# Row normalisation of a vision tower on GpSimd instead of VectorE, with new tables of the order of work

**Profile.** The page is one execution under the profiler, slowest core; times in us unless marked ns, Lnnn a source line. Parts: engine busy times, 40 slices in busy tenths (PEclk is TensorE's granted clock), DMA queues, the critical chain, the costliest instruction groups (busy, mean ns, idle before and its releaser), DMA issues. The chain is left out here.

```text
span 994.5 us, 26933 instructions; the slowest of 8 cores (982.3 to 994.5 us)
## 1 busy us (share of the span) xinstructions
PE 854.5 (86%) x10357; PEld 659.7 (66%) x10357; DVE 841.6 (85%) x3223; ACT 464.9 (47%) x1074; POOL 313.4 (32%) x480
## 2 busy tenths in 40 slices
PE   4789999999989988567577887796999999999898
PEld 3567766667666665355455554465787888888897
DVE  3558899999999965489979899998999999999972
ACT  0126666777667756454444543453425242433210
POOL 1013333323333333305646633243222322322210
PEclk9779999999999978786788887697999999999868
DMA  8354463344543330420000000000000000000000
GB/s 249 54 97 87 95 87 52 51 55 75 70 55 52 51 51 2 128 96 2 4 11 10 5 5 4 1 5 27 3 18 4 18 4 14 3 14 3 11 2 8
DMA packets 43804, 39.36 MB, mean 40 GB/s; under 512 B 4830, under 2 KB 42297, under 8 KB 43356
## 3 DMA queue, kind: packets, MB, share of 16 engines
q1 hardware_dynamic: 43676, 37.64, 20.1%
HBM read 16.23 MB, written 1.63 MB: 18 GB/s over the span
## 5 line engine op out<-in xcount | busy, mean ns | idle before, releaser
L565 DVE TENSOR_REDUCE negmax<-S 99x2 f32<-99x394 f32 x256 | 132.8, 560 | 27.2 <-PE S L311 25.5
L443 ACT ACTIVATE probs<-ST 99x396 f32<-99x396 f32 x256 | 114.2, 498 | 58.6 <-PE ST L322 56.3
L1568 PE MATMUL f_IN<-f_zT,f_wd 128*128 128x256 f32 (+1 forms) x448 | 110.9, 400 | 2.4 <-PEq L723 2.3
L1153 DVE MATCH_REPLACE8 f_act<-a_top,f_act 128x198 f32<-128x198 f32 (+1 forms) x312 | 104.3, 341 | 0.0
L1568 PEld LDWEIGHTS f_IN<-f_zT,f_wd 128*128 128x128 f32 x448 | 87.2, 215 | 25.0 <-issue 10.9
L1600 PE MATMUL f_OT<-f_wu,f_act 128*128 128x128 f32 (+1 forms) x832 | 100.3, 284 | 0.6 <-issue 0.6
L1600 PEld LDWEIGHTS f_OT<-f_wu,f_act 128*128 128x128 f32 (+1 forms) x832 | 99.6, 196 | 1.4 <-issue 0.8
L1147 DVE MAX8 a_top<-f_act 128x8 f32<-128x198 f32 (+1 forms) x312 | 85.0, 343 | 9.9 <-issue 7.9
L1647 ACT ACTIVATE f_act<-f_IN 128x512 f32<-128x512 f32 (+1 forms) x112 | 61.8, 552 | 60.8 <-PE f_IN L1568 60.5
L311 PE MATMUL S<-ks,qs 96*99 96x198 bf16 x512 | 77.4, 263 | 8.8 <-DVE negmax L565 4.0
L1582 PEld LDWEIGHTS f_AA<-f_hotp,f_hot 64*128 64x128 bf16 x4800 | 64.5, 95 | 28.6 <-issue 26.7
(11 more groups left out here) (203 smaller groups left out, 1755.2 us busy)
## 6 DMA issues: line engine op xcount, KB each, us to landing
qs<-parts SPq DMA_DIRECT2D x96, 99.0 KB, 3.5
ks<-parts SPq DMA_DIRECT2D x96, 99.0 KB, 4.6
xbuf<-x_in SPq DMA_DIRECT2D x8, 588.0 KB, 11.1
wts<-layer_in SPq DMA_DIRECT2D x4, 772.0 KB, 4.8
f_wd<-wdown_in SPq DMA_DIRECT2D x1, 2048.0 KB, 12.2
f_wu<-wup_in SPq DMA_DIRECT2D x1, 2048.0 KB, 16.8
f_hx<-tokens SPq DMA_DIRECT2D x6, 128.0 KB, 2.1
f_hr<-tokens SPq DMA_DIRECT2D x6, 128.0 KB, 2.5
```

Source lines behind the costliest of these rows:

```text
L443: A.activation(probs[:, p, hh].rearrange("p k w -> p (k w)"), ST[:, hh, 0:2 * W], ACT.Exp, scale=float(HD) ** -0.5).then_inc(st_taken, 1)
L565: V.tensor_reduce(negmax[:, j, :, 2 * p + hh], S[:, hh, 0:2 * W].rearrange("p (q k) -> p q k", q=2)[:, :, 0:TOK], axis=AX.X, op=ALU.max, n ...
L1153: mr = V.match_replace(left[0:rows[t], par, t, :], top[0:rows[t], t, 8 * r:8 * r + 8], src[0:rows[t], t, :], 0.0)
L1568: mm = nc.tensor.matmul(IN[k % 2][:, m * step:m * step + step], wd[:, 2 * k + m, :], zT[:, par].rearrange("p (c t) -> p c t", c=2)[:, :, 0 ...
```

**Old kernel.**

| | us |
|---|---|
| median of 3 runs | 999.91 (999.14 to 1001.36) |
| profiled execution, its own time | 996.26 |
| its span, slowest core | 994.5 |
| spans of the 8 cores | 982.3 to 994.5 |

**Task.**

```python
def layernorm(x, w, b):
    mu = jnp.mean(x, axis=-1, keepdims=True)
    var = jnp.mean(jnp.square(x - mu), axis=-1, keepdims=True)
    return (x - mu) * jax.lax.rsqrt(var + EPS) * w + b
...
for i in range(DEPTH):                       # 4
    y = layernorm(h, ln1_w[i], ln1_b[i])
    qkv = (y @ qkv_w[i] + qkv_b[i]).reshape(B, NTOK, 3, HEADS, hd)
    ...
    attn = jax.nn.softmax(jnp.einsum('bhnd,bhmd->bhnm', q, k) * scale, axis=-1)
    o = jnp.einsum('bhnm,bhmd->bhnd', attn, v)
    o = o.transpose(0, 2, 1, 3).reshape(B, NTOK, DIM)
    h = h + (o @ proj_w[i] + proj_b[i])
    y = layernorm(h, ln2_w[i], ln2_b[i])
    y = jax.nn.gelu(y @ fc1_w[i] + fc1_b[i], approximate=False)
    h = h + (y @ fc2_w[i] + fc2_b[i])
```

**Change tried.** The four instructions of `norm1` and `norm2` are taken out of VectorE's program and put into GpSimd's, with the same operation and the same tiles. GpSimd now waits for its own `rstd`, and for the transposes of the round before to have read z. VectorE, ahead of writing new means, waits until z of the round before is made. All tables of the order are replaced by new ones, those of TensorE, ScalarE, VectorE, GpSimd and the DMA queue; the new `nudge` arguments are empty dictionaries and shift nothing. The normalisation at the tower's end (`norm3`) stays on VectorE.

```diff
@@ -63,26 +63,31 @@
 TWO_ONES = float(np.array([0x3F803F80], np.uint32).view(np.float32)[0])
 SLOTS = 4 * PAIR
 PERIOD = 32
-DELAY = {0: 0.144, 1: 0.16, 2: 0.227, 3: 0.249, 4: 0.204, 5: 0.174, 6: 0.036, 7: 0.068, 8: 0.008, 9: -0.011, 10: -0.045, 11: 0.01, 12: -0.104, 13: -0.117, 14: -0.218, 15: -0.278}
+DELAY = {0: 0.155, 1: 0.048, 2: 0.099, 3: 0.097, 4: 0.118, 5: 0.207, 6: 0.167, 7: 0.125, 8: 0.107, 9: 0.115, 10: 0.053, 11: 0.012, 12: -0.002, 13: -0.067, 14: -0.125, 15: 0.006}
 
 LATER = (('stats2', 0), ('norm2', 0), ('rstd2', 0), ('add', 1), ('ln2', 0), ('f1', 0), ('f1', 1), ('f2', 0))
 LEAD = 7
 RING = 3
-PE_AT = [(-15.506, 'ln1', 0), (-14.641, 'q', 0), (-13.864, 'k', 0), (-11.124, 'v', 0), (-1.362, 'max', 0), (0.714, 'max', 1), (2.634, 'attend', 0), (3.711, 'attend', 1), (6.064, 'turn', 0), (6.513, 'attend', 2), (7.047, 'attend', 3), (7.568, 'turn', 1), (7.829, 'oT', 0), (8.172, 'proj', 0), (11.547, 'ln2', 0), (11.918, 'f1', 0), (11.999, 'f1', 1), (13.255, 'f2', 0)]
-ACT_AT = [(-15.018, 'ln1', 0), (-14.421, 'high', 0), (-12.733, 'high', 1), (-1.204, 'max', 0), (1.311, 'max', 1), (4.789, 'oraw', 0), (7.099, 'oraw', 1), (7.587, 'oT', 0), (11.621, 'ln2', 0), (12.124, 'f1', 0), (12.224, 'f1', 1)]
-DVE_AT = [(-17.667, 'stats1', 0), (-15.863, 'norm1', 0), (-12.631, 'split', 0), (-12.487, 'split', 1), (-11.593, 'v', 0), (6.492, 'o', 0), (7.837, 'o', 1), (8.498, 'proj', 0), (8.935, 'stats2', 0), (11.075, 'norm2', 0), (12.691, 'f2', 0)]
-POOL_AT = [(-15.771, 'rstd1', 0), (-2.77, 'max', 0), (3.772, 'max', 1), (10.462, 'add', 0), (11.984, 'rstd2', 0), (12.142, 'add', 1)]
...
+PE_AT = [(-16.605, 'ln1', 0), (-14.934, 'q', 0), (-13.898, 'k', 0), (-12.71, 'v', 0), (-1.782, 'max', 0), (1.678, 'max', 1), (2.728, 'attend', 0), (4.365, 'attend', 1), (5.611, 'turn', 0), (6.442, 'attend', 2), (6.689, 'attend', 3), (7.003, 'turn', 1), (7.913, 'oT', 0), (8.665, 'proj', 0), (11.123, 'ln2', 0), (11.634, 'f1', 0), (12.229, 'f1', 1), (12.657, 'f2', 0)]
+ACT_AT = [(-15.321, 'ln1', 0), (-14.953, 'high', 0), (-12.871, 'high', 1), (-1.204, 'max', 0), (0.961, 'max', 1), (4.657, 'oraw', 0), (8.458, 'oraw', 1), (8.533, 'oT', 0), (11.669, 'ln2', 0), (12.253, 'f1', 0), (12.325, 'f1', 1)]
+DVE_AT = [(-18.118, 'stats1', 0), (-13.573, 'split', 0), (-12.819, 'split', 1), (-12.61, 'v', 0), (6.556, 'o', 0), (7.695, 'o', 1), (8.446, 'proj', 0), (8.481, 'stats2', 0), (13.354, 'f2', 0)]
+POOL_AT = [(-16.604, 'rstd1', 0), (-14.23, 'norm1', 0), (-2.789, 'max', 0), (2.157, 'max', 1), (6.158, 'add', 0), (10.463, 'rstd2', 0), (11.91, 'norm2', 0), (13.024, 'add', 1)]
+PE_AHEAD = [0.197, 0.581, -0.164, 0.431, 0.44, -0.08, -0.186, 0.469]
+PE_HEADS = [0.922, 0.536, 0.683, -0.105, -0.508, -0.127, -0.356, -0.577]
...
+DVE_AHEAD = [0.111, -0.353, 0.32, 0.734, 0.621, 0.222, 0.291, 0.314]
...
+DVE_FIRST = [(-18.795, 'emb', 0)]
+DVE_LAST = [(14.439, 'stats3', 0), (15.737, 'norm3', 0)]
+POOL_LAST = [(13.576, 'rstd3', 0)]
+SP_LAST = [(15.992, 'cls', 0)]
+SP_FIRST = [(-21.759, 'load', 0)]
...
+SP_AT = [(-36.289, 'stack', 0), (-23.282, 'max', 0), (-22.595, 'max', 1)]
 
 
 def build_tower(nc, ctx, B, DEPTH, x_in, base_in, convw_in, layer_in, ident_in, normw_in, cls_in, attw_in,
...
@@ -515,6 +521,7 @@
             def aggregate(n, norm):
 
                 upto(dve, stats_done[norm], 2 * PAIR * (n + 1))
+                upto(dve, z_done[norm], number(n, 0))
                 for j in range(PAIR):
                     for c in range(2):
                         agg = V.bn_aggr(mv[:, norm, j, c, :], stats[:, norm, j, c, :])
...
@@ -631,10 +638,6 @@
                         taken(dve, "proj", m, a)
                         statistics(m, 1, a)
                         aggregate(m, 1)
-                    elif what == "norm1":
-                        normalise(m, 0, a)
-                    elif what == "norm2":
-                        normalise(m, 1, a)
                     elif what == "split":
                         split(m, a)
                     elif what == "v":
@@ -656,6 +659,17 @@
                 P.tensor_scalar(rstd[:, norm], mv[:, norm, :, :, 1], EPS, None, ALU.add).then_inc(veps_done[norm], 1)
                 upto(pool, veps_done[norm], n + 1)
                 P.tensor_tensor(rstd[:, norm], rstd[:, norm], neghalf[:], ALU.pow).then_inc(rstd_done[norm], 1)
+
+            def normalise(n, norm):
+
+                if n:
+                    ready(pool, ("ln1", "ln2")[norm], n - 1, 0)
+                upto(pool, rstd_done[norm], n + 1)
+                for j in range(PAIR):
+                    for c in range(2):
+                        zz = P.tensor_scalar(z[:, norm, j, c, :], h[:, img(n) + j, c, :], mv[:, norm, j, c, 0:1],
+                                             rstd[:, norm, j, c:c + 1], ALU.subtract, ALU.mult)
+                    zz.then_inc(z_done[norm], 1)
 
             def add_bias(n, norm):
 
@@ -687,11 +701,15 @@
             pool.wait_ge(pool_filled, 2)
             P.memset(vaug[:, :, :, :, :, 0:HD + 1], 1.0).then_inc(filled, 1)
             P.memset(vaug[:, :, :, :, :, HD + 1:32], 0.0).then_inc(filled, 1)
-            for what, m, a in walk(POOL_AT, (), POOL_LAST):
+            for what, m, a in walk(POOL_AT, (), POOL_LAST, nudge=POOL_NUDGE):
                     if what == "rstd3":
                         deviations(m + NG, 0)
                     elif what == "rstd1":
                         deviations(m, 0)
+                    elif what == "norm1":
+                        normalise(m, 0)
+                    elif what == "norm2":
+                        normalise(m, 1)
                     elif what == "rstd2":
                         deviations(m, 1)
                     elif what == "add":
```

More of the change, by code:

```diff
@@ L73 @@
-DVE_AT = [(-17.667, 'stats1', 0), (-15.863, 'norm1', 0), (-12.631, 'split', 0), (-12.487, 'split', 1), (-11.593, 'v', 0), (6.492, 'o', 0), (7.837, 'o', 1), (8.498, 'proj', 0), (8.935, 'stats2', 0), (11.075, 'norm2', 0), (12.691, 'f2', 0)]
-POOL_AT = [(-15.771, 'rstd1', 0), (-2.77, 'max', 0), (3.772, 'max', 1), (10.462, 'add', 0), (11.984, 'rstd2', 0), (12.142, 'add', 1)]
-PE_AHEAD = [0.032, -0.499, -0.033, 0.94, 0.905, 0.383, 0.262, -0.225]
-PE_HEADS = [0.324, 0.191, -0.429, -0.255, -0.311, 0.526, 0.195, -0.505]
@@ new lines @@
+PE_AHEAD = [0.197, 0.581, -0.164, 0.431, 0.44, -0.08, -0.186, 0.469]
+PE_HEADS = [0.922, 0.536, 0.683, -0.105, -0.508, -0.127, -0.356, -0.577]
+ACT_HEADS = [0.87, -0.08, 0.411, 0.374, 0.601, -0.071, -0.023, -0.367]
+DVE_AHEAD = [0.111, -0.353, 0.32, 0.734, 0.621, 0.222, 0.291, 0.314]
+PE_FIRST = [(-19.826, 'emb', 0)]
+DVE_FIRST = [(-18.795, 'emb', 0)]
[3 more added lines that the diff above has]
+SP_FIRST = [(-21.759, 'load', 0)]
@@ L88, in build_tower @@
+PE_NUDGE = {}
+ACT_NUDGE = {}
+DVE_NUDGE = {}
+POOL_NUDGE = {}
+SP_NUDGE = {}
+SP_AT = [(-36.289, 'stack', 0), (-23.282, 'max', 0), (-22.595, 'max', 1)]
 def build_tower(nc, ctx, B, DEPTH, x_in, base_in, convw_in, layer_in, ident_in, normw_in, cls_in, attw_in,
@@ L130, in build_tower, with walk @@
         WK = [bank(f"WK{i}") for i in range(3)]
-        def walk(table, first=(), last=(), ahead=None, heads=None):
+        def walk(table, first=(), last=(), ahead=None, heads=None, nudge={}):
             at = [(begin[n] + t, n, what, k) for n in range(NT) for t, what, k in table
@@ L144, in walk @@
                     at += [(begin[n] + slot + heads[slot], n, "heads", (j, p)) for n in range(NT)]
+            at = [(t + nudge.get((what, n, k), 0), n, what, k) for t, n, what, k in at]
             return [(what, n, k) for _, n, what, k in sorted(at, key=lambda e: e[:2])]
         place = {}
-        for piece in walk(PE_AT, PE_FIRST):
+        for piece in walk(PE_AT, PE_FIRST, nudge=PE_NUDGE):
             if piece[0] != "attend":
@@ L242, in _ @@
                 load_x(i)
-            for what, n, k in walk(SP_AT, SP_FIRST, SP_LAST):
+            for what, n, k in walk(SP_AT, SP_FIRST, SP_LAST, nudge=SP_NUDGE):
                 if what == "stack":
@@ L428, in _ @@
             pe.wait_ge(ident_loaded, 16)
-            pieces(walk(PE_AT, PE_FIRST, ahead=PE_AHEAD, heads=PE_HEADS)[1:])
+            pieces(walk(PE_AT, PE_FIRST, ahead=PE_AHEAD, heads=PE_HEADS, nudge=PE_NUDGE)[1:])
         @block.scalar
@@ L485, in gelu @@
                              bias=w(n, F1B + hh, F1B + hh + 1)).then_inc(is_taken("f1", n, k), 1)
-            for what, m, a in walk(ACT_AT, heads=ACT_HEADS):
+            for what, m, a in walk(ACT_AT, heads=ACT_HEADS, nudge=ACT_NUDGE):
                     if what == "heads":
@@ L610, in _ @@
             dve.wait_ge(base_done, 1)
-            for what, m, a in walk(DVE_AT, DVE_FIRST, DVE_LAST, ahead=DVE_AHEAD):
+            for what, m, a in walk(DVE_AT, DVE_FIRST, DVE_LAST, ahead=DVE_AHEAD, nudge=DVE_NUDGE):
                     if what == "emb":
```

**Effect.** Slower: a run takes 4.9% more time than it did.

The changed kernel takes 1049.13 us, median of 5 runs, against 999.91 us; the ratio is 1.0491, with a 95% interval of 1.0446 to 1.0536. The prediction was 989 us, faster. It was slower, far outside the range.

What follows compares the result with a forecast made beforehand. Mid-tower, TensorE and VectorE are both almost full and delay each other; relieving VectorE makes TensorE the limit. Gains 8 + 3 - 2 = 9 us, some 10 with the new order, give 989 us, range 975 to 1004.

Steps and rivals of the forecast that it cites:

- VectorE's relief: Mid-tower: 26.5 us of normalising leaves VectorE, so half of TensorE's 17 us idle goes: 8 us, plus 3 from four rounds outside.
- The price of the operation: GpSimd's normalisation of 128 elements estimated at 480 ns, its 96 instructions in the stretch at 46 us.
- my 2 us: Latency of normalisations each 0.6 us longer, paid in the first and last rounds, where little else runs: 2 us in all.
- The new order: New order of pieces in the tower: expected to help, bringing the net gain of 9 us to some 10.
- The memory port: VectorE's 32 casts may lose 0.1 to 0.2 us more each beside GpSimd's added work, in part hidden.
- The way to the other side: GpSimd's microsecond pieces hold up casts and bias additions, adding 0.8 us a round before the next scores: 1012 us.

**Why the prediction was wrong.**

**The main cause.** The normalised rows z now reach TensorE's transposes later, and TensorE, which works in order, stands for them in every round: 53.3 us in total instead of 10.5, while the tower ends 49.8 us later (460.1 instead of 410.3). A group of four normalisations takes GpSimd 3.14 us where VectorE took 1.10. That it is the lateness of z and not GpSimd's load is shown by a kernel that kept the new tables and gave GpSimd the very same work as a copy that nobody reads, while VectorE made z early: 1019.1 us, against 1049.1. Without the copy it was 1011.2 us. With VectorE's z put some 2 us too late by its place in the order, and GpSimd no busier than before, the tower ended as late as in the changed kernel (462.4 us; 1060.0 us for the whole): the same loss with no normalising on GpSimd at all.

The end of the tower compares these kernels better than the whole time does, as the same stages behind it take 579 to 602 us, with the clock granted there (0.86 to 0.81). Its end as the median of the 8 cores, and TensorE's wait for z on the slowest core:

| kernel | tower ends, us | wait for z, us | whole kernel, us |
|---|---|---|---|
| before | 408.0 | 10.5 | 999.9 |
| new tables, VectorE makes z early | 424.7 | 22.6 | 1011.2 |
| the same, and GpSimd makes an unread copy | 428.4 | 24.4 | 1019.1 |
| old tables, GpSimd makes z | 426.5 | 24.6 | 1027.3 |
| changed kernel | 458.8 | 53.3 | 1049.1 |
| changed kernel, half the columns on GpSimd | 418.7 | 30.6 | 1022.5 |
| new tables, VectorE makes z late | 463.7 | 48.0 | 1060.0 |
| the same, and GpSimd makes an unread copy | 471.9 | 52.4 | 1073.8 |
| changed kernel, transposes and feed-forward products later | 480.6 | 28.1 | 1067.5 |

The last row doesn't follow the wait for z: there VectorE waits 57.5 us for the product that ends the round.

In points of the ratio to the kernel before: new tables with an early z from VectorE 1.2, GpSimd's occupied time and port 0.9 more, the late z 2.9 more, 4.9 in all (rounded). By the end of the tower it is 17, 4 and 30 of 51 us. The last term is the net of VectorE's relief, which the copy kernel doesn't have.

**The price of the operation was too low.** I had drawn a line from 4 elements (228 ns) to 512 elements of an addition (1267 ns) and read off 480 ns for 99x128. It measured 797 ns in the median and 832 in the mean. The addition is another operation, and its cost per element says nothing for this one: a kernel with 64 columns instead of 128 took 580 ns, so here an element costs 3.4 ns ((797 - 580) / 64), and the addition's slope was 2.0. The Trainium skill, page "GPSIMD Engine Reference", section 4.1 (Engine selection), advises VectorE for elementwise work on a tile and calls GpSimd about two times slower for two inputs and roughly at line rate for one. The first half agrees in kind (797 against 340 ns); the second half does not hold here: this operation reads one tile, besides two columns of scalars, and took 2.3 times VectorE's 340 ns.

**Where it was paid was wrong, and that weighed more.** I had the extra latency paid in the first and last rounds only, 2 us in all, since the middle of the tower has other work to fill in. But TensorE, which works in the order of its table, didn't fill in: what could run stood behind the wait, and VectorE then waited 2.06 us for scores behind it. The kernel with half the columns on GpSimd shows it. It took 27 us off GpSimd's normalising (124 x 217 ns), and the tower ended 41 us sooner (419.1 us). The right price alone, 2.0 us longer for a group of four instead of 0.6, would have made my 2 us about 7, and the forecast some 995 us: still faster.

**VectorE's relief brought nothing.** I reckoned that 26.5 us less on VectorE between 100 and 350 us would let TensorE use half of its 17 us of idle, 11 us in all with the rounds outside. VectorE's busy share did fall, from 228.8 to 178.4 us of 250, but partly because fewer rounds fit in, and TensorE's idle went up to 33 us. VectorE's waits ahead of its reductions over the whole tower went from 27 to 84 us. Two engines at 91 and 93% in a ring of dependences are not a case of "free one and the other speeds up"; here the chain between them set the pace as much as their load.

**The new order did not help.** I gave it a little credit without looking at it. The diff had the answer: from the projection to the transposes of the second norm TensorE's table went from 3.4 slots (11.547 - 8.172) to 2.5 (11.123 - 8.665), so z was due sooner just as it became slower. With the old tables the move alone makes the tower end 18.7 us later, with the new ones 49.8. In the former VectorE also waits 16.4 us for GpSimd's bias additions, so a part of its cost is GpSimd's load there. Moving both transposes later in TensorE's order, together with the two feed-forward products, did not give it back: 1067.5 us, with the wait now in front of VectorE's additions to h. So the remedy isn't shown; only the cause is.

**The memory port was about right.** I expected up to 0.2 us more for each of the 32 casts. The cast and the subtraction behind it took 38.3 us together before and 41.3 after (12.4 + 28.9), 0.09 us more for each pair: a term of 3 us. It moved from the cast (624 to 387 ns in the mean) to the subtraction (571 to 902 ns), as the additions on GpSimd came later. The Trainium skill, page "SBUF — State Buffer", section "SBUF: two separate sides", says that the pair of ports which VectorE and GpSimd share is an exclusive lock: a VectorE operation with two inputs in SBUF and a GpSimd operation that reads SBUF exclude each other, and the later one waits until the other is done. The trace agrees for the bias additions: the subtraction took 1.52 us where it began 0.2 us into a GpSimd addition of 1.28 us, and 0.57 us with nothing beside it. It doesn't for the normalisation, which reads SBUF too: beside it the subtraction took 0.57 to 0.70 us, with no wait for a whole instruction of 0.8 us. So the 100 us more of GpSimd's work hardly touched these two.

**The clock** went the wrong way too and had not been in the sum. The granted clock between 100 and 350 us fell from 0.99 to 0.92 of the 2.4 GHz level, so part of the time was at 1.2 GHz. It fell behind the stands: from 206 to 209 us TensorE was busy 1.25 us of 3 at a clock of 1.00, then the clock was 0.71 up to 211 us and 0.62 up to 214, and eight products that began at 210.24 took 2.03 us where they took 1.12 before. Over the tower, TensorE's matmuls take 20.8 us longer (375.3 instead of 354.5) at a mean clock of 0.89 instead of 0.94, and its idle time grows by 29.1. So by the trace some 21 of the 50 us are slower matmuls, which come with the waits, and the rest is idle time. The clock is no cause of its own for the whole: the kernel with the later transposes had 0.96 and was slower still, and the move under the old tables ended its tower 18.7 us later at 0.98.

The way to the other side that I had named, new waits in the chain of a round, was the right one, but I gave it 0.8 us a round and 1012 us. It was 4.2 us a round (25.0 instead of 20.8), and it fell at the transposes of z; the casts, which I had named beside it, lost little.

**What to carry to other kernels.**

When work moves to a less busy but slower engine, ask first when its result is due and who stands in order behind it; the donor's load comes second. Price an operation only from a row of the same operation, and where none exists, let the range hold a factor of two. When an order is given by tables, compare the distance from producer to consumer in both versions, and check in the trace that an "undo" experiment really makes the thing on time: the same VectorE work at two places in its order ended the tower 39 us apart. Compare the stage that the edit touches, too, and not only the whole time: with half the columns the kernel gained 27 us and its tower 41.

**What the runs showed of the hardware.**

GpSimd's subtract-and-multiply with per-row scalars took 797 ns on 99x128 and 580 ns on 99x64 in fp32, where VectorE took 340 ns for 99x128. A GpSimd addition of 512 elements from two tiles took 1279 ns, so four of the first (3.14 us) cost 2.5 times one addition of as many elements.

In a schedule as tight as this one the time can be very sensitive to one engine's order: VectorE's two normalising pieces moved by 0.9 and 0.7 of a slot changed the end of the tower from 463.7 to 424.7 us (medians of the cores) and the granted clock between 100 and 350 us from 0.90 to 0.97 (slowest cores).

VectorE's subtraction of 128x396 from two tiles in SBUF took 0.57 us alone, 0.57 to 0.70 us beside GpSimd's normalisation, and 1.52 us where it began 0.2 us into a GpSimd addition of 512 elements from two tiles.
